# First pass of a graph stack: natural tiles in three places, split two quarters ahead

**Profiler page.** The page is one execution under the profiler, slowest core; times in us unless marked ns, Lnnn a source line. Parts: engine busy times, 40 slices in busy tenths (PEclk is TensorE's granted clock), DMA queues, the critical chain, the costliest instruction groups (busy, mean ns, idle before and its releaser), DMA issues.

```text
span 1240.2 us, 16358 instructions
## 1 busy us (share of the span) xinstructions
PE 1227.7 (99%) x6124; PEld 1026.0 (83%) x6124; DVE 984.8 (79%) x1320; ACT 890.7 (72%) x1474; POOL 99.4 (8%) x84
## 2 busy tenths in 40 slices
PE   8999999999999999999999999999999999999998
PEld 7888888888888887888888788888887888888886
DVE  8998877787777888998989988665648955559887
ACT  6777777877777898888888887655538844458774
POOL 1000100010010222122112111010000000000000
PEclk9999999999999999999999999999999999999999
DMA  9877778778878988999899999675657975767894
GB/s 320 311 288 281 272 272 293 283 275 296 299 290 294 336 307 314 317 365 336 323 333 350 337 344 368 242 280 206 236 198 248 345 260 204 276 234 304 303 385 159
DMA packets 116687, 362.17 MB, mean 292 GB/s; under 512 B 5760, under 2 KB 12672, under 8 KB 116608
## 3 DMA queue, kind: packets, MB, share of 16 engines
q1 hardware_dynamic: 112384, 359.03, 79.8%
q10 hardware_dynamic: 4224, 2.10, 0.6%
HBM read 291.90 MB, written 69.21 MB: 291 GB/s over the span
## 4 chain that ended last, share of the span: by engine, by line
PE 88%; DVE 7%; SPq 2%; ACT 1%; issue 1%; DMA 0%; DVEq 0%; ACTq 0%
PE psP L1193 21%; PE psT L1193 12%; PE psP L1195 10%; PE psT L1242 9%; PE psQ L1193 7%; PE psT L1195 6%; PE psQ L1167 5%; PE psQ L1169 5%; PE psQ L1168 5%; PE psQ L1195 3%; DVE lo L964 3%; PE psE L1204 3%; DVE lo L1105 1%; SPq L427 1%; DVE x L824 1%
## 5 line engine op out<-in xcount | busy, mean ns | idle before, releaser
L1105 DVE TENSOR_TENSOR lo<-raw,hi 128x1024 fp32r<-128x1024 f32 x231 | 277.8, 1228 | 101.1 <-ACT hi L719 100.6
L719 ACT ACTIVATE hi<-raw 128x1024 fp32r<-128x1024 f32 x231 | 241.1, 1058 | 126.7 <-PE psP L1195 69.4
L943 DVE TENSOR_TENSOR lo<-stage,hi 128x1024 fp32r<-128x1024 f32 x128 | 156.4, 1222 | 58.9 <-ACT hi L618 57.9
L1193 PE MATMUL psP<-hi,h_hi 128*128 128x512 f32 x496 | 165.8, 415 | 1.3 <-DVE lo L857 1.1
L857 DVE TENSOR_TENSOR lo<-raw,hi 128x1024 fp32r<-128x1024 f32 x128 | 155.6, 1217 | 2.8 <-ACT hi L576 2.4
L1193 PE MATMUL psP<-lo,h_hi 128*128 128x512 f32 x496 | 154.0, 392 | 0.0
L610 ACT ACTIVATE stage<-psT 128x512 f32<-128x512 f32 x256 | 148.8, 587 | 6.4 <-PE psT L1242 5.3
L1195 PE MATMUL psP<-hi,h_lo 128*128 128x512 f32 x496 | 153.0, 390 | 0.0
L576 ACT ACTIVATE hi<-raw 128x1024 fp32r<-128x1024 f32 x128 | 134.4, 1050 | 10.0 <-PE psP L1169 6.2
L618 ACT ACTIVATE hi<-stage 128x1024 fp32r<-128x1024 f32 x71 | 75.2, 1059 | 90.8 <-PE psQ L1169 90.5
L1242 PE MATMUL psT<-ident,raw 128*128 128x128 f32 x1024 | 133.7, 273 | 0.4 <-ACT stage L610 0.3
(11 more groups left out here) (205 smaller groups left out, 2035.2 us busy)
## 6 DMA issues: line engine op xcount, KB each, us to landing
raw<-adjT_scratch SPq DMA_DIRECT2D x144, 1024.0 KB, 5.2
raw<-in_adj_dram SPq DMA_DIRECT2D x122, 1024.0 KB, 7.4
adjT_scratch<-stage SPq DMA_DIRECT2D x64, 1024.0 KB, 5.2
keep<-in_adj_dram SPq DMA_DIRECT2D x4, 1024.0 KB, 11.7
keep<-adjT_scratch SPq DMA_DIRECT2D x3, 1024.0 KB, 4.9
raw<-in_adj_dram SPq DMA_DIRECT2D x4, 512.0 KB, 5.7
out_dram<-x ACTq DMA_DIRECT2D x8, 256.0 KB, 4.3
acc<-adjT_scratch SPq DMA_DIRECT2D x1, 1024.0 KB, 7.1
```

Source lines behind the costliest of these rows:

```text
L719: act.activation(hi_at(place2(n)), tile2(n), ACT.Copy).then_inc(a_hi, 1)
L943: dve.tensor_tensor(lo_t, t_dst(q), f32(hi_t), ALU.subtract).then_inc(t_lo, 1)
L1105: dve.tensor_tensor(lo_at(place2(n)), tile2(n), f32(hi_at(place2(n))), ALU.subtract).then_inc(a_lo, 1)
L1193: pe.matmul(dst[:, b, :], wh, m[:, half[b]], start=opens, stop=False)
```

**Timings so far.**

| what | value |
|---|---|
| time, median of 3 runs (lowest to highest) | 1241.98 us (1241.82 to 1242.84) |
| the profiled execution's own time | 1242.01 us |
| its span | 1240.2 us |
| TensorE busy (PE) | 1227.7 us, 99% |
| VectorE busy (DVE) | 984.8 us, 79% |
| ScalarE busy (ACT) | 890.7 us, 72% |
| share of the chain that ended last: PE, DVE, ACT | 88%, 7%, 1% |
| VectorE busy from 200 to 300 us, in slab 1 and 2 | 78.30 us of 100 |
| VectorE busy from 430 to 445 us, in slab 3 | 13.57 us of 15 |
| natural load, issue to landing (median) | 7.4 us for 1024 KB |

**Computes.**

```python
h = relu(layernorm(x))
deg_r, deg_c = A.sum(1, keepdims=True), A.T.sum(1, keepdims=True)   # 0 -> 1
x = x + (A / deg_r) @ h @ W_in + (A.T / deg_c) @ h @ W_out          # layer 0
x = x + (A.T @ relu(layernorm(x))) / A.sum(0)[:, None]              # layer 1
h = relu(layernorm(x)); x = x + concat([h, A @ h]) @ W2             # layer 2
h = relu(layernorm(x))                                              # layer 3
x = x + swish(A @ swish(A @ h @ W3 + b) @ W3 + b)
```

**Change tried.** Natural tile g of the pass (counted through all slabs) now has place 0, 1 or 4 by g mod 3, in place of 0 or 1 by g mod 2. ScalarE rounds the tile of two quarters ahead in each quarter, and VectorE makes its `lo` there; the last two quarters of a slab make the first two tiles of the next slab. The wait for the place counts one product further back, so it is for the same product in time as before. In slab 0 three tiles are rounded ahead of quarter 0.

```diff
+        def nat_place(J, q):
+            return (0, 1, 4)[(J * SLOTS + q) % 3]
...
-                if not (first and q < 2):
-                    act.wait_ge(nat_used, g - 1)
-                act.activation(hi[:, q % 2, :], nat_tile(q), ACT.Copy,
+                if g > 2:
+                    act.wait_ge(nat_used, g - 2)
+                act.activation(hi_at(nat_place(J, q)), nat_tile(q), ACT.Copy,
...
             def slab(J, first=False, last=False):
-                natural_hi(J, 0, first)
                 if first:
+                    natural_hi(J, 0, first)
...
+                    natural_hi(J, 2, first)
...
-                    if q + 1 < SLOTS and not (first and q == 0):
-                        natural_hi(J, q + 1, first)
+                    if q + 2 < SLOTS:
+                        if not (first and q == 0):
+                            natural_hi(J, q + 2, first)
+                    elif not last:
+                        natural_hi(J + 1, q + 2 - SLOTS, False)
...
-                dve.tensor_tensor(lo[:, q % 2, :], nat_tile(q), f32(hi[:, q % 2, :]), ALU.subtract).then_inc(nat_lo, 1)
+                place = nat_place(J, q)
+                dve.tensor_tensor(lo_at(place), nat_tile(q), f32(hi_at(place)), ALU.subtract).then_inc(nat_lo, 1)
...
-                    if q + 1 < SLOTS and not (first and q < 2):
-                        natural_lo(J, q + 1)
+                    if q + 2 < SLOTS:
+                        if not (first and q == 0):
+                            natural_lo(J, q + 2)
+                    elif not last:
+                        natural_lo(J + 1, q + 2 - SLOTS)
...
-                        tile_product(q, q % 2, q == 0, q == SLOTS - 1,
+                        tile_product(q, nat_place(J, q), q == 0, q == SLOTS - 1,
```

More of the change, by code:

```diff
@@ L872, in slab @@
             def slab(J, first=False, last=False):
-                natural_lo(J, 0)
                 if first:
+                    natural_lo(J, 0)
                     dve.wait_ge(tile0_hi, 1)
```

**Predicted.** The prediction took TensorE to bound the first pass; gains of 1.7, 0.4 and 0.5 us sum to 2.6 us, so 1242.0 - 2.6 = 1239.4 us, with a range of 1237.3 to 1242.0 us.

**Effect.** About level: a run takes 0.15% less time than it did.

The kernel after takes 1240.19 us (median of 22 runs), against 1242.09 us before (22 runs): 1.90 us less, ratio 0.9985 with a 95% interval of 0.9979 to 0.9991. The profiled execution has a span of 1238.5 us, 1.7 us less than before.

What follows compares the result with a forecast made beforehand.

Steps and rivals of the forecast that it cites:

- Slab 0: In slab 0 one product in four opens 0.25 us late for its `lo`; over seven groups 1.7 us come back.
- Slab 3: In slab 3 VectorE is nearly as full as in slab 0; an estimated 0.4 us gained.
- Slabs 1 and 2 and the borders between slabs: Slab 1 quarters follow each other at 3.64 us, none longer than its equals, so nothing gained there; borders not named.
- Hand-over: At the hand-over to the second pass TensorE idles 1.2 us; other engines arrive one tile lighter, 0.5 us back.
- Start: At slab 0's start the 1.1 us `lo` wait goes but counts nothing: TensorE waits for the 5.08 us store instead.
- The feared loss: ScalarE stands 1 us for each group's first tile, delaying `psT` copies; a fifth reaching TensorE in 31 groups loses 6 us.
- this bad case: Late loads of each group's first tile lose 6 us less 2.6 gained, 1245.5 us; slower by over 0.2% had chance 0.06.

**Why the prediction was right.**

The forecast was 1239.4 us, from three gains: 1.7 us in slab 0, 0.4 in slab 3 and 0.5 at the hand-over to the second pass, 2.6 us in all, with nothing for the start. Measured were 1240.19 us against 1242.09 before, a gain of 1.90 us. That is in the stated range and in the direction forecast, but 0.8 us from the middle, and it lies within 0.2%, while the larger chance, 0.50, was given to a gain beyond that.

The main cause of the gain is the one named. In slab 0 one product in four waited for the `lo` of its natural tile, because VectorE came to it last in a crowded quarter, and a quarter more of slack hides that. With two quarters ahead in slab 0 alone the kernel took 1240.73 us, 1.4 of the 1.9 us. With the old depth and two places, and only one copy of VectorE moved behind that `lo`, it took 1240.87 us, and slab 0 from product 7 to product 30 (products are counted from 0 in each slab) fell from 85.37 to 83.90 us; with the change it takes 83.81. With the third place but the old depth it took 1242.21 us, so the place is only what makes the depth possible.

Term by term, from the traces before and after:

- Slab 0: 1.7 us forecast, as seven groups of 0.25; 1.56 measured. There are six such products, those of tiles 8, 12 and so on to 28, because only these follow a quarter in which VectorE both copies `psQ` and splits `h`. Their quarters took 3.84 to 3.89 us before and take about 3.62 now.
- Slab 3: 0.4 us estimated, 0.40 measured. The estimate came from VectorE being nearly full, with no piece of the chain behind it, so that the size fits is partly luck. Its kind is right: here too products waited for their `lo`, by 0.03 to 0.1 us each. With two ahead in slabs 1 to 3 alone the same stretch gave 0.35.
- Slabs 1 and 2 and the borders between slabs: nothing forecast, and from product 30 of slab 0 to an early product of slab 3 the two kernels take 250.77 and 250.83 us. A quarter of 3.62 us holds twelve matmuls of 512 columns, which start 0.23 us apart, and 0.9 us of transposes: TensorE has no gap to fill. The Trainium skill, page "TensorE: Matmul & The Clock Gate", section "Back-to-back issue gap", has N / 2.4 + 2.5 ns for an isolated one, an estimate of 216 ns for 512 columns, which the 0.23 us bear out within a tenth. For a sustained stream of 512 columns it has 131 ns, which these matmuls do not come near; the measured 0.23 us decide.
- Hand-over: 0.5 us estimated, 0.22 measured, the term that was mis-sized most. It was read from an idle time of 1.2 us without asking what ended it. What TensorE waits for there is one `lo` of a transposed tile (0.59 us before, 0.53 after) and one of the second pass (0.60 and 0.60), and the change gives slack to neither. Only 0.06 of the 0.22 us lie in these waits; nearly all the rest had come in the quarters ahead of them.
- Start: the forecast called a wait of 1.1 us for a natural `lo` the only one listed, and had it go and give nothing, as the first store of transposed tiles is the later of the two. Three smaller or earlier waits stand in that list beside it (1.5 us for `ident`, 0.3 for `stage`, 0.2 for a transposed `lo`), of which none bears on the sum. The 1.1 us went, and the wait behind that store was 2.10 us instead. In this pair of traces the stretch up to product 5 even lost 0.46 us, since the store landed 5.70 us after its issue instead of 5.08. With slab 0 alone two ahead, which has the same start, ScalarE's copy behind that store came at 25.94 us, and before it came at 26.02. So the late landing is not shown to come from the change. That the store hides the gain is seen in the traces: with the six small loads moved behind it ScalarE's copy came 1.85 us sooner and TensorE's wait fell to 0.16 us. The times point the same way, as the change was then worth 2.70 us instead of 1.90, but their intervals overlap.

The feared loss was that the first tile of each group is wanted 7.3 instead of 10.9 us after its load is issued. From 30 to 480 us ScalarE waited for a natural load once, for 0.3 us. So the loss was rightly held unlikely, but the reason given, over 2 us of slack in ScalarE's copies of `psT`, does not hold. In the third quarter of a group, where that tile is now rounded just ahead of the copies, the first copy ends at 48.20 + 0.58 = 48.78 us in slab 0 of the kernel before, and the transposes that need it open at 48.92; in slab 1 of the kernel after it is 151.78 + 0.58 = 152.36 and 152.90. The slack is 0.14 and 0.54 us there, and 1.5 to 2.1 us only in every other quarter. What kept the loss away is that the loads landed in time, and of that the forecast had given no ground: this part came out right by luck. With slab 0 alone two ahead one such load came 0.25 us late, and product 7 was 0.35 us late for it. The sum of this bad case was also off by a little: 1242.0 + 6 - 2.6 is 1245.4 us, not 1245.5.

The Trainium skill, page "Perfetto Trace Analysis", section "DMA Instruction — HWDGE (DVE, Sync)", says that the reported span of a DMA instruction leaves out the moving of the data, and that the closing semaphore write can come surprisingly late where the target is HBM. The trace agrees with the first: the first two stores of transposed tiles are issued from 20.75 us on in 0.98 us, and the first lands after 5.70. No run here separates the second.

**What to carry to other kernels.**

Before deepening a buffer, find the products whose piece of the chain is longer than its equals, and read in order of time what the feeding engine did just before: here six pauses of a quarter microsecond were a matter of order on VectorE, and moving one copy cured them as well as a third buffer and a deeper lookahead, at the price of 0.48 us at the end of the slab, where the moved copy stood ahead of another `lo`. Before leaning on slack, read it in the very quarter where the delay would fall: ScalarE's copies had 2 us in some quarters and 0.14 in the one that mattered. A wait that is removed ahead of a second one that ends later gives nothing by itself, so both have to be taken. And in a stretch where the bounding engine's equal pieces follow each other at one distance, more lookahead buys nothing.

**What the runs showed of the hardware.**

What SyncE issued next behind the first natural loads was held for microseconds, a load or a store. In the kernel after it was the first of six loads of 64 KB, held for 7.65 us; with the small loads moved away it was the first two stores, held for 6.37 us. So the 7.65 us are not the small load's own cost. The other five kept SyncE for 3.4 us more, and behind the second group of stores all six took it from 35.84 to 40.11 us, 4.3 us. Less was moved meanwhile: 17 to 22 us went at 239 GB/s, and with the stores issued in their place at 338 GB/s. At that rate the 384 KB of the six would be an estimated 1.2 us. The windows of the kernel after and of the one with the small loads later:

```profile
17.00:22.00 5.00, 5.00 (x31) 4.13 (x30) 4.97 (x15) 3.62 (x11) 0.00 (x0) 1.00 0.87 239
```

```profile
17.00:22.00 5.00, 5.00 (x30) 4.12 (x30) 4.96 (x15) 3.44 (x11) 0.00 (x0) 1.00 1.05 338
```

The list of waits names a pause only where it is plain. The six of 0.25 us in slab 0 stand in no list, since the ends of matmuls are modelled. They show in the distances of the chain, and the timeline has 0.22 us of idle weight load ahead of the product at 53.79 us, put down to `issue` and not to the `lo` that ended 0.15 us before it.
